# Projections of token blocks 2 to 4 as three fp16 products instead of one fp32 product, and VectorE's program as one straight line

### What is the reference?

```python
def _L0_attn_ref(x, W_attn, W_k2, W_proj):
    q, k = jnp.split(x @ W_attn, 2, axis=-1)         # then split into 16 heads, as is v = x
    scores = jnp.einsum('bhtd,bhsd->bhts', q, k) * scale
    attn = jax.nn.softmax(jnp.where(causal, scores, NEG_INF), axis=-1)
    y = jnp.einsum('bhts,bhsd->bhtd', attn, v)
    e = v[:, :, 1:, :] - y[:, :, :-1, :]
    k2 = _heads(x[:, :-1, :] @ W_k2, H)
    qa = -jax.nn.leaky_relu(-q[:, :, 1:, :] * scale, negative_slope=LEAKY_SLOPE)
    ka = jax.nn.sigmoid(MA_K * (k2 * scale))
    w = jnp.tril(jnp.einsum('bhtd,bhsd->bhts', qa, ka))
    y2 = jnp.einsum('bhts,bhsd->bhtd', w, e)         # then shifted by one token
    return merge(y) @ W_proj + merge(y2) @ W_proj

x = x + _layernorm(_L0_attn_ref(_layernorm(x), W_attn, W_k2, W_proj))
x = x + _layernorm(_L0_ffn_ref(_layernorm(x), w_gate, w_up, w_down))   # silu(gate) * up, then down
```

### What does the change do?

For blocks 2 to 4 (`n` from 1) the S and F projections multiply fp16 parts. After the projections of block 1 a new step W scales each of the three weight matrices by a power of two and splits it into a high part (ScalarE) and a low part (VectorE). Step X writes the transposed inputs as a high part (ScalarE) and a low part (VectorE, new) in place of one fp32 copy. Every fp32 matmul of these blocks becomes three fp16 matmuls into the same sum: high by high, low by high, high by low. Since the sums come out scaled, the scales further on change (`kasc`, `qsc`, `lksc`, and 1.0 in the split of queries and keys). The maximum of the weights that gives the scales is taken over three matrices, not two. VectorE's loop over blocks becomes nested `If`/`Else`: the path without maxima lies in one line, and each `Else` holds the whole rest of the program with maxima.

```diff
+PRODUCTS = [(0, 0), (1, 0), (0, 1)]
+WPARTS = (2, 1, 0)
+
...
-    first += [("F", (0, 0)), ("F", (0, 1))] + [("R", (0, i)) for i in range(TPB)]
+    first += [("W", (i,)) for i in WPARTS] + [("F", (0, 0)), ("F", (0, 1))] + [("R", (0, i)) for i in range(TPB)]
...
+            wparts = sbe("w_parts", [P, 2, KT, 3 * C], F16)
...
+        xparts = xt[:].rearrange("p k t -> p (k t)").bitcast(F16).rearrange("p (k h t) -> p k h t", k=KT, h=2)
...
                         if name == "X":
                             n, k = args
                             step_up(act, name, *args)
-                            nc.scalar.copy(xt[:, k], bank).then_inc(done, 1)
+                            if n:
+                                nc.scalar.copy(xparts[:, k, 0], bank).then_inc(xt_hi, 1)
+                            else:
+                                nc.scalar.copy(xt[:, k], bank).then_inc(done, 1)
                         elif name in ("S", "K"):
 
                             n, s = args if name == "S" else (NQ, 2 * args[0] + K)
                             step_up(act, name, *args)
                             at_least(act, stored[s], 2 * 16 * n)
                             act.wait_ge(scale_ready, 3)
-                            nc.scalar.activation(hi_lo[:, s, 0], bank, ACT.Copy, scale=scale_of(s % 2) if name == "S" else KA_UNIT).then_inc(hi_ready, 1)
+                            nc.scalar.activation(hi_lo[:, s, 0], bank, ACT.Copy, scale=KA_UNIT if name == "K" else 1.0 if n else scale_of(s % 2)).then_inc(hi_ready, 1)
+                        elif name == "W":
+                            i, = args
+                            act.wait_ge(scale_ready, 3)
+                            of = slice(i * C, (i + 1) * C)
+                            nc.scalar.activation(wparts[:, 0, :, of], w[:, :, of], ACT.Copy, scale=sc[:, i:i + 1]).then_inc(w_hi, 1)
...
-                            nc.scalar.activation(kex[:, 2 * c:2 * c + 2], bank.rearrange("p (i c) -> p i c", c=C), ACT.Tanh, scale=MA_SCALE / 2).then_inc(done, 1)
+                            if n:
+                                act.wait_ge(scale_chain, 5)
+
+                            nc.scalar.activation(kex[:, 2 * c:2 * c + 2], bank.rearrange("p (i c) -> p i c", c=C), ACT.Tanh, scale=kasc[:] if n else MA_SCALE / 2).then_inc(done, 1)
...
-                        nc.vector.tensor_scalar(leak[:], src, LEAK, None, ALU.mult).then_inc(qa_chain, 1)
+                        dve.wait_ge(scale_chain, 5)
+                        nc.vector.tensor_scalar(leak[:], src, lksc[:], None, ALU.mult).then_inc(qa_chain, 1)
                         dve.wait_ge(qa_chain, m + 1)
-                        nc.vector.scalar_tensor_tensor(qat[:, m], src, SCALE, leak[:], ALU.mult, ALU.min).then_inc(qa_ready, 1)
-
-                    scale = KA_UNIT if name == "K" else scale_of(s % 2)
+                        nc.vector.scalar_tensor_tensor(qat[:, m], src, qsc[:], leak[:], ALU.mult, ALU.min).then_inc(qa_ready, 1)
+
+                    scale = KA_UNIT if name == "K" else scale_of(s % 2) if n == 0 or name == "V" else 1.0
...
-                    parts_of = w[:, :, C:3 * C].rearrange("p k (h c) -> p h k c", h=2)
+                    parts_of = w[:].rearrange("p k (h c) -> p h k c", h=3)
                     nc.vector.tensor_reduce(wmax[:], parts_of, AX.XY, ALU.max, apply_absolute_value=True).then_inc(wmax_ready, 1)
...
+                    nc.vector.tensor_scalar(kasc[:], wpow[:, 0:1], MA_SCALE / (2 * W_UNIT), None, ALU.mult).then_inc(scale_chain, 1)
+                    nc.vector.tensor_scalar(qsc[:], wpow[:, 2 - Q:3 - Q], SCALE / W_UNIT, None, ALU.mult).then_inc(scale_chain, 1)
+                    nc.vector.tensor_scalar(lksc[:], wpow[:, 2 - Q:3 - Q], LEAK / W_UNIT, None, ALU.mult).then_inc(scale_chain, 1)
...
+                    elif name == "X":
+                        n, k = args
+                        if n:
+                            bank, done, use = taken("X", n, k)
+                            dve.wait_ge(xt_hi, KT * (n - 1) + k + 1)
+                            nc.vector.tensor_tensor(xparts[:, k, 1], bank, xparts[:, k, 0], ALU.subtract).then_inc(done, 1)
+                    elif name == "W":
+                        i, = args
+                        of = slice(i * C, (i + 1) * C)
+                        dve.wait_ge(w_hi, WPARTS.index(i) + 1)
+                        nc.vector.scalar_tensor_tensor(wparts[:, 1, :, of], w[:, :, of], sc[:, i:i + 1], wparts[:, 0, :, of], ALU.mult, ALU.subtract).then_inc(w_lo, 1)
                     elif name in ("S", "K", "V"):
                         split(name, *args)
                         if name == "S" and args[1] == 3:
                             products(args[0])
                     elif name == "B":
                         bounded(*args)
+                        dve.wait_ge(flag_ready, args[0] + 1)
+                        return dve.value_load(flag[0:1, args[0]:args[0] + 1], min_val=0, max_val=1)
...
-                for q in range(GROUPS):
-                    n = q // NG
-                    if q % NG == 0 and n < NQ:
-                        dve.wait_ge(flag_ready, n + 1)
-                        slow = dve.value_load(flag[0:1, n:n + 1], min_val=0, max_val=1)
-                        with dve.If(slow > 0):
-                            maxima(n)
-                    for u in range(UNITS[q]):
-                        if u == LAG and q:
-                            o_evac(q - 1)
-                        for name, args in steps_after(FIRST[q] + u):
-                            step(name, args)
-                o_evac(GROUPS - 1)
-                for name, args in steps_after(ALL):
-                    step(name, args)
+
+                def groups_of(n, straight):
+
+                    slow = None
+                    for q in range(NG * n, NG * n + NG if n < OWN else GROUPS):
+                        for u in range(UNITS[q]):
+                            if u == LAG and q:
+                                o_evac(q - 1)
+                            for name, args in steps_after(FIRST[q] + u):
+                                if name != "B":
+                                    step(name, args)
+                                elif straight:
+                                    slow = step(name, args)
+                                else:
+                                    bounded(*args)
+                    return slow
+
+                def tail():
+                    o_evac(GROUPS - 1)
+                    for name, args in steps_after(ALL):
+                        step(name, args)
+
+                def all_with_maxima(first):
+                    for n in range(first, NQ):
+                        maxima(n)
+                        groups_of(n, False)
+                    tail()
+
+                def attention(n, slow):
+
+                    with dve.If(slow < 1):
+                        after = groups_of(n, True)
+                        if n < OWN:
+                            attention(n + 1, after)
+                        else:
+                            tail()
+                    with dve.Else():
+                        all_with_maxima(n)
+
+                attention(0, first_slow)
...
-                        last = nc.tensor.matmul(bank, w[:, k, c0:c0 + P], xt[:, k], start=(k == 0), stop=(k == KT - 1), skip_group_check=True)
+                            nc.tensor.matmul(s_ps[:, 1, 0:3], pr[0:3, 0, 0, 0, 0:P], wdiag[:], start=True, stop=True).then_inc(wpow_up, 1)
+                        if n == 0:
+                            last = nc.tensor.matmul(bank, w[:, k, c0:c0 + P], xt[:, k], start=(k == 0), stop=(k == KT - 1), skip_group_check=True)
+                            continue
+                        pe.wait_ge(w_lo, WPARTS.index(c0 // C) + 1)
+                        for i, (of_w, of_x) in enumerate(PRODUCTS):
+                            last = nc.tensor.matmul(bank, wparts[:, of_w, k, c0:c0 + P], xparts[:, k, of_x], start=(k == 0 and i == 0), stop=(k == KT - 1 and i == 2), skip_group_check=True)
...
-                            last = nc.tensor.matmul(bank[:, i * C:(i + 1) * C], xt[:, k, tok], w[:, k, 0:C], start=(k == 0), stop=(k == KT - 1), skip_group_check=True)
+                            out = bank[:, i * C:(i + 1) * C]
+                            if n == 0:
+                                last = nc.tensor.matmul(out, xt[:, k, tok], w[:, k, 0:C], start=(k == 0), stop=(k == KT - 1), skip_group_check=True)
+                                continue
+                            pe.wait_ge(w_lo, WPARTS.index(0) + 1)
+                            for j, (of_w, of_x) in enumerate(PRODUCTS):
+                                last = nc.tensor.matmul(out, xparts[:, k, of_x, tok], wparts[:, of_w, k, 0:C], start=(k == 0 and j == 0), stop=(k == KT - 1 and j == 2), skip_group_check=True)
```

(51 more changed lines are left out.)

### What does the profiler show before the change?

How to read it: one execution, slowest core, us unless ns; L and a number is a source line. 1 busy time by engine, 2 the same in 40 slices (tenths; PEclk the granted TensorE clock), 3 DMA queues, 4 the chain that set the end, 5 groups by cost and what they waited for, 6 DMA issues and landing times.

```text
span 414.7 us, 8973 instructions; the slowest of 8 cores (410.3 to 414.7 us)
## 1 busy us (share of the span) xinstructions
PE 376.3 (91%) x3490; PEld 158.1 (38%) x3490; DVE 150.2 (36%) x467; ACT 300.4 (72%) x369; POOL 87.1 (21%) x181
## 2 busy tenths in 40 slices
PE   6878989789999999999988999999999999997972
PEld 2343333223232433223322234454454455545441
DVE  3772443511413520243203021222226543432755
ACT  1217767497969899888899999889887897780040
POOL 7104352124032104011030304121101033201010
PEclk9989999899999999999999999999999999999997
DMA  6567563200253120125103342420100000000000
GB/s 154 146 184 190 180 179 100 64 14 0 80 127 89 41 77 0 40 77 147 32 31 129 69 132 84 128 48 8 40 9 2 8 2 9 2 27 2 0 2 29
DMA packets 35413, 27.78 MB, mean 67 GB/s; under 512 B 10897, under 2 KB 34578, under 8 KB 35346
## 3 DMA queue, kind: packets, MB, share of 16 engines
q1 hardware_dynamic: 35362, 27.12, 24.2%
HBM read 16.63 MB, written 10.49 MB: 65 GB/s over the span
## 4 chain that ended last, share of the span: by engine, by line
PE 72%; ACT 11%; issue 8%; DVE 5%; DMA 3%; POOL 0%; SPq 0%; DVEq 0%; ACTq 0%; POOLq 0%
PE o_ps L977 26%; PE s_ps L960 18%; ACT probs L554 9%; PE aux_ps L1018 8%; PE aux_ps L1027 4%; DMA w_all<-in_w_k 3%; PE s_ps L1183 2%; PE aux_ps L1061 2%; PE aux_ps L1070 2%; PE aux_ps L1116 2%; PE aux_ps L1125 1%; PE aux_ps L1093 1%; PE aux_ps L1098 1%; PE o_ps L1007 1%; PE aux_ps L1007 1%
## 5 line engine op out<-in xcount | busy, mean ns | idle before, releaser
L554 ACT ACTIVATE probs<-s_ps 128x1024 f32<-128x1024 f32 (+3 forms) x312 | 273.3, 930 | 47.2 <-PE s_ps L960 44.8
L977 PE MATMUL o_ps<-probs,v_and_one 128*32 128x256 f32 (+3 forms) x1728 | 150.4, 445 | 0.8 <-POOL probs L490 0.8
L960 PE MATMUL s_ps<-q_stack,k_stack 52*128 52x256 f16 (+3 forms) x864 | 113.6, 307 | 11.9 <-ACT probs L554 10.5
L960 PEld LDWEIGHTS s_ps<-q_stack,k_stack 52*128 52x128 f16 x864 | 33.5, 93 | 142.1 <-ACT probs L554 95.2
L490 POOL TENSOR_SCALAR_AFFINE_SELECT probs<-probs 128x256 f32<-128x256 f32 x128 | 51.0, 408 | 144.4 <-ACT probs L554 143.1
L977 PEld LDWEIGHTS o_ps<-probs,v_and_one 128*32 128x32 f32 x1728 | 40.3, 108 | 42.2 <-issue 23.1
L499 POOL TENSOR_TENSOR e_padded<-v_next,y_padded 128x256 f32<-128x256 f32 (+1 forms) x20 | 12.5, 625 | 127.3 <-DVE y_padded L764 127.3
L1018 PE MATMUL aux_ps<-xn_t,w_all 128*128 128x512 f32 x64 | 34.6, 636 | 0.0
L661 DVE SCALAR_TENSOR_TENSOR parts_sb<-aux_ps,part_scale,parts_sb 128x512 f16<-128x512 f32 x16 | 12.0, 750 | 42.5 <-ACT parts_sb L579 42.2
L749 DVE COPY o_t<-o_ps 128x512 f32<-128x512 f32 (+1 forms) x20 | 11.6, 581 | 34.8 <-PE o_ps L977 34.4
L1027 PE MATMUL aux_ps<-w_all,xn_t 128*128 128x256 f32 x64 | 19.4, 439 | 3.2 <-DVE state L770 3.2
(11 more groups left out here) (122 smaller groups left out, 301.6 us busy)
## 6 DMA issues: line engine op xcount, KB each, us to landing
parts_dram<-parts_sb SPq DMA_DIRECT2D x20, 256.0 KB, 2.5
k_stack<-parts_dram SPq DMA_DIRECT2D x16, 192.0 KB, 3.5
q_stack<-parts_dram SPq DMA_DIRECT2D x16, 192.0 KB, 3.8
parts_dram<-parts_sb SPq DMA_DIRECT2D x20, 128.0 KB, 2.5
x_block<-in_x SPq DMA_DIRECT2D x4, 512.0 KB, 6.8
xn_dram<-xn_block SPq DMA_DIRECT2D x4, 512.0 KB, 5.3
v_next<-xn_dram SPq DMA_DIRECT2D x12, 128.0 KB, 2.7
ka_stack<-parts_dram SPq DMA_DIRECT2D x4, 192.0 KB, 3.9
```

Of the source, the lines that this page charges most:

```text
L554: nc.scalar.activation(pr[:, unit % PRING, half, :, t0:t1], s_ps[:, 2 * half:2 * half + 2, t0:t1], ACT.Exp, scale=exp_scale).then_inc(prob ...
L960: last = nc.tensor.matmul(s_ps[:, 2 * half + odd, at + t0:at + LEN[q]], ks[of, pair, chunk * P:(chunk + 1) * P], qs[of, pair, OFF[q] + t0: ...
L977: last = nc.tensor.matmul(o_ps[PAD * j:PAD * (j + 1), q % 2, t0:LEN[q]], va[:, chunk, v0:v0 + PAD], pr[:, unit % PRING, j // 2, j % 2, at ...
```

### How long did it take before?

| | |
|---|---|
| time, median of 3 runs (lowest to highest) | 416.83 us (416.51 to 417.22) |
| time of the profiled execution | 416.42 us |
| its span, slowest core (all cores) | 414.7 us (410.3 to 414.7) |
| TensorE matmuls busy | 376.3 us, 91% |
| ScalarE busy | 300.4 us, 72% |
| VectorE busy | 150.2 us, 36% |
| GpSimd busy | 87.1 us, 21% |
| chain of waits that ended last, by engine | TensorE 72%, ScalarE 11%, issue 8%, VectorE 5%, DMA 3% |
| S projections, line 1018, matmul records | 64, 34.6 us busy |
| F projections, line 1027, matmul records | 64, 19.4 us busy |

### What was expected?

TensorE was taken to set the pace, at 72% of the chain of waits. Projections -9.4, branch -3.6 and maximum +0.6 us sum to -12.4 us, 404.4 us; with a little for jumps 405 us, range 400 to 412 us.

### Faster or slower?

New time over old: 0.9747, so faster.

The kernel after takes 406.4 us (405.26 to 406.93, 4 runs), the kernel before 416.76 us (416.51 to 417.22): 10.4 us less, ratio 0.9747 with a 95% interval of 0.9724 to 0.9769. The forecast was 405 us, range 400 to 412 us. One run of the kernel without branches further down, 435.89 us with the four cores of one die at a lower clock, is left out of its time.

The account below looks back on a forecast made before the run.

Parts of the forecast that it names:

- an S product saves 0.40 us and an F product 0.19 us, 14.2 us in all: Projections of blocks 2 to 4: three fp16 matmuls replace each fp32 product, 24 of either kind, 14.2 us of TensorE's time.
- two thirds of that come back, since ScalarE leaves no more room: Same projections: ScalarE, busy 23.08 of 27.00 us in block 4's S stretch, limits the gain to -9.4 us.
- the straight line removes VectorE's 3.60 us of issue: Behind block 3's layer norm statistics: VectorE's branch over the maxima leaves the chain, -3.6 us.
- the maximum over three matrices costs 0.6 us: Maximum of the weights: three matrices instead of two lengthen 1.23 us on the chain by half, +0.6 us.
- the splits of the weights and of X's low parts fall into idle time: New splits on ScalarE and VectorE (36% busy): they fall into idle time, with no term in the sum.
- jumps at VectorE's end cost a little: VectorE's end: jumps over Else bodies add a little, taking the sum from 404.4 to 405 us.
- the strongest way to a slower kernel: VectorE's end: four Else jumps at 3.60 us each, half the projections' gain lost, about 421 us; slower 0.07.

### Why the forecast of 405 us held, and which of its steps did not

The stretches named here are cut at ScalarE's exponentials, medians of 8 cores; the "head" of block 2's attention is its first group of four heads. An S product is one of the projections to queries and keys (512 columns), an F product one to the keys of the linear attention (256 columns); each block has 8 of either.

**The main cause.** TensorE's fp32 projections stood one by one on the chain that sets the time, and three fp16 products are shorter than one fp32 product: 0.75 us instead of 1.05 us with 512 columns, 0.38 instead of 0.53 us with 256. With the products alone, under VectorE's old loop, block 3's attention fell from 99.5 to 95.2 us and the last three groups of block 2's from 49.4 to 47.2 us, 6.5 us; with the straight line alone both stayed at 99.5 and 49.4 us. The second cause is VectorE's branch at the head of block 2: with the straight line alone this group fell from 21.0 to 17.2 us and with both parts to 16.0 us; the 1.2 us between are its 8 F products at 0.15 us.

**The sum as it came.** Products from block 2's attention on: -7.7 us (4.3 + 2.2 + 1.2). Branch: -3.8 us. Block 1's attention: -1.2 us. Start: +0.6 us. End: +2.0 us. Together -10.1 us from medians of one execution each, against -10.4 us measured. The terms of block 1's attention and of the start are smaller than what these two stretches vary from core to core.

**Step: an S product saves 0.40 us and an F product 0.19 us, 14.2 us in all.** Too much. It took the pace of long rows of equal fp16 matmuls (0.216 and 0.114 us each). Three alone between other work took 0.75 us, not 0.65, and six with 256 columns 0.76 us, not 0.68: some 0.1 us more for each visit. So 0.30 and 0.15 us are saved, 24 x 0.45 = 10.8 us. The Trainium skill (FP8 and Floating Point Precision, TensorE Precision Notes) says that true fp32 is four passes through the array. By an estimate from that, three passes of four would make 0.80 us out of 1.06 us, and this case's 0.75 us agrees with it roughly.

**Step: two thirds of that come back, since ScalarE leaves no more room.** Too little. Block 3's attention holds 8 S and 16 F products, 4.8 us by the measured saving, and gave 4.3 us, 90%; the three groups of block 2 gave 2.2 of 2.4 us. ScalarE was busy for 85% of the stretch of block 4's S projections and is for 90% now; both kinds of idle time still fit. How near it is was shown by leaving out one more of the three products (high weights by low inputs): only 63% of that came back in block 3's attention. By luck the two wrong factors nearly cancelled: 14.2 x 2/3 = 9.4 us was forecast, and what came is 7.7 us and the 1.2 us of block 1.

**Step: the straight line removes VectorE's 3.60 us of issue.** The wait was the right one, and 3.8 us came at that place, but that the size fits is in part luck. 3.60 us was the longest of the eight cores' waits (2.05 to 3.60 us), and TensorE waited there for VectorE for 1.7 to 3.2 us. On two cores the head of block 2 took 18.9 and 19.1 us, which is 1.7 and 1.9 us more than with the straight line alone, as long as TensorE's wait was there. On the other six TensorE's clock stood at half for 3.4 us soon behind the wait, and the head took another 1.6 us. Nor is the wait a fixed price: in the kernel with the products under the old loop it was 4.4 to 5.25 us in one piece, behind the same branch, and that swallowed the F products' gain and more (head of block 2 22.1 us). There a second wait, behind the branch at the head of block 1's attention, fell on X's new low part, and this stretch rose from 33.1 to 34.6 us in place of giving the S products' gain. So the products without the straight line brought 3.9 us, the straight line without the products 2.8 us, and both together 10.4 us.

**Step: the maximum over three matrices costs 0.6 us.** 1.23 us became 1.67 us, 0.4 us.

**Step: the splits of the weights and of X's low parts fall into idle time.** Not wholly. In block 1's attention TensorE waits longer for the normalised inputs of block 2, since VectorE now loads the flag ahead of their layer norm and stands idle there for 0.9 to 1.7 us (before 0.1 us). The waits (engine, tile, line, what it waited for: us in total, times, longest) of the kernel before and of the one after:

```profile
PE aux_ps L1047 <- DVE xn_block L635: 1.9, 2, 1.5
```

```profile
PE aux_ps L1122 <- DVE xn_block L655: 5.6, 2, 3.7
```

Each line adds up two waits, and only the later one is for block 2: 0.5 us before and 3.7 us after on these two cores, in the median of eight cores 0.5 and 1.8 us. With the straight line alone this wait is 1.3 us, with the products alone 0.2 us, so the flag's place makes most of it. X's low part costs a wait too: on five of eight cores TensorE waits for it in block 1's attention, 0.2 to 1.5 us. This stretch holds 8 S products, 2.4 us, and fell by 1.2 us only.

**Step: jumps at VectorE's end cost a little.** 0.6 us was added; they cost 2.0 us. They were also the strongest way to a slower kernel, at 14.4 us for four. It is one jump with two loads of instructions behind it, and the first (2.8 us) runs beside the last store. With 32 instructions that are never run added to the last `Else` body, one load was left ahead of the end, which took 40.3 us in place of 42.2 us; without any branch it took 40.3 us too and the kernel 404.2 us.

### What carries over to other kernels?

Where one fp32 product at a time stands between other matmuls on TensorE's chain, price its fp16 replacement by a short visit of the same length in the trace, not by the pace of a long row of matmuls; here 90% of the gain came back where ScalarE was idle for a tenth of the stretch. Keep VectorE's path that is always taken free of jumps; where one must stay, look at what follows it in the trace, because the wait behind it depended on where the code lay, and another change moved it. Look also at what a change puts behind a jump that was free so far. When two parts of a change meet in a stretch, measure each alone: here 3.9 and 2.8 us made 10.4 us.

### What did the runs show of the hardware?

In these traces loads of instructions fall between a jump of VectorE and the end of its wait behind it, and at the end of the program the wait depends on the landing. The branch itself takes 0.04 to 0.07 us in the trace's records; the waits are 2.8 us (behind the jump at the end) and 4.4 to 5.25 us (at the head of block 2 in the kernel with the products alone). The Trainium skill (Advanced Engine Details and Errata, Control Flow Timing) gives about 108 ns for a compare-and-branch. The records here show less, and either is small beside the waits. On the queue that loads at VectorE's waits a load is 8 KB (0.13 MB in 16 packets). The Trainium skill (Advanced Engine Details and Errata, ISA Cache) says that the cache has two lines of 16 KB. The piece measured on this queue is smaller. That 32 unexecuted instructions took 2 us off the end fits pieces with borders; which instruction lies at which border was not tried.

Stretches at half of TensorE's clock made the loss at the head of block 2 larger. In the kernel before, six of eight cores show half the clock (1.2 in place of 2.4 GHz) for 3.4 us soon after TensorE had waited for VectorE at the head of block 2; in the kernel after, none does there. Two windows of the kernel before and one of the kernel after (stretch, length, busy us of TensorE, its weight loads, VectorE, ScalarE, GpSimd with the number of instructions, TensorE's granted clock, DMA share, GB/s):

```profile
66.46:72.30 5.84, 5.41 (x42) 2.56 (x40) 1.72 (x7) 4.97 (x7) 0.59 (x1) 1.00 0.52 138
75.80:79.00 3.20, 3.20 (x14) 0.45 (x13) 1.13 (x4) 1.02 (x1) 0.00 (x0) 0.50 0.38 118
```

```profile
66.40:82.40 16.00, 16.00 (x144) 6.23 (x141) 9.09 (x36) 14.31 (x19) 4.37 (x9) 1.00 0.40 109
```

So the gain at the head of block 2 is a wait and, on six cores, the slow stretch that followed it. What the slow stretch costs is seen between the cores: beyond TensorE's wait and the 17.2 us of the kernel with the straight line alone, the head of block 2 took 1.6 us more on the six cores with such a stretch and 0.1 us more on the two without. Block 1's attention varies in the same way: in the kernel before it takes 33.1 us on the six cores without such a stretch and 34.7 us on the two with one; after, 30.7 to 32.1 us on five and 32.9 to 34.3 us on three. In the kernel after these three include the two slowest cores, whose time counts. That the wait causes the slow stretch is read from their order in the traces and not shown: in the kernel before it followed TensorE's waits of 2.1 to 3.2 us on six cores and not those of 1.7 and 1.9 us on two.
